# Pole spectra kept in SBUF across all samples, centring in 64-row halves, four weight buffers

**Trace summary.** The page is one execution under the profiler, slowest core; times in us unless marked ns, Lnnn a source line. Parts: engine busy times, 40 slices in busy tenths (PEclk is TensorE's granted clock), DMA queues, the critical chain, the costliest instruction groups (busy, mean ns, idle before and its releaser), DMA issues.

```text
span 962.7 us, 20042 instructions
## 1 busy us (share of the span) xinstructions
PE 818.9 (85%) x7510; PEld 606.4 (63%) x7510; DVE 573.6 (60%) x1157; ACT 506.6 (53%) x1098; POOL 331.0 (34%) x198
## 2 busy tenths in 40 slices
PE   1499999999985555565769999999999999999993
PEld 1499999999983444444556566666656566666551
DVE  5987778876302233333356766677676667767553
ACT  0788889988840111111214555564555646555653
POOL 1233321333000000000003555555655555565665
PEclk9689999999996777777779999999999999999997
DMA  9543533915958889999820535444453534444332
GB/s 370 214 144 133 166 142 139 210 66 51 374 190 309 325 309 399 399 392 399 270 48 2 178 130 198 147 149 162 153 174 132 197 141 151 167 153 150 141 125 109
DMA packets 63875, 187.89 MB, mean 195 GB/s; under 512 B 21276, under 2 KB 43292, under 8 KB 53532
## 3 DMA queue, kind: packets, MB, share of 16 engines
q1 hardware_dynamic: 63838, 187.39, 55.7%
HBM read 145.17 MB, written 42.21 MB: 195 GB/s over the span
## 4 chain that ended last, share of the span: by engine, by line
issue 32%; PE 19%; POOL 17%; ACT 12%; DMA 12%; DVE 6%; SPq 2%; POOLq 0%; ACTq 0%; DVEq 0%
POOL region_x L408 15%; DMA region_s<-spec_x 10%; ACT region_u L702 7%; PE ps L479 6%; ACT region_d L710 5%; PE ps L535 4%; PE ps L441 3%; PE ps L462 2%; DVE gn_st L841 2%; PE ps L547 2%; POOL l_r L400 2%; SPq L293 1%; DVE region_l L964 1%; DVE ln_st L875 1%; DMA region_x<-in_x 1%
## 5 line engine op out<-in xcount | busy, mean ns | idle before, releaser
L400 POOL TENSOR_TENSOR l_r<-l_w,minus_half 128x8 f32<-128x8 f32 x64 | 105.4, 1647 | 459.3 <-DVE l_w L1008 459.2
L702 ACT ACTIVATE region_u<-ps,ln_r 128x128 f32<-128x128 f32 x512 | 168.3, 496 | 11.0 <-DVE ln_r L889 11.0
L408 POOL TENSOR_TENSOR region_x<-region_x,region_u 128x1024 f32<-128x1024 f32 x64 | 151.5, 2367 | 6.5 <-ACT region_x L792 6.5
L993 DVE TENSOR_TENSOR region_x<-ps,region_x 128x1024 f32<-128x1024 f32 x64 | 78.4, 1225 | 115.4 <-PE ps L657 115.4
L386 POOL TENSOR_SCALAR region_x<-region_x,gn_ab 128x1024 f32<-128x1024 f32 x64 | 75.8, 1212 | 162.2 <-DVE gn_ab L868 162.2
L462 PE MATMUL ps<-c_dft,region_u 128*128 128x128 f32 x1024 | 126.3, 280 | 1.2 <-ACT region_u L702 0.9
L778 ACT ACTIVATE region_x<-l_r 128x512 f32<-128x512 f32 x64 | 40.2, 629 | 162.8 <-POOL l_r L400 162.8
L462 PEld LDWEIGHTS ps<-c_dft,region_u 128*128 128x128 f32 x1024 | 121.8, 193 | 2.8 <-ACT region_d L710 1.7
L612 PE MATMUL ps<-region_u,skip_s 128*128 128x512 f32 x256 | 120.6, 594 | 2.0 <-DVE region_u L987 1.7
L754 ACT ACTIVATE region_l<-ps 16x1152 f32<-16x1152 f32 (+1 forms) x32 | 34.2, 1068 | 161.8 <-PE ps L535 161.6
L875 DVE BATCH_NORM_STATS2 ln_st<-ps 128x6 f32<-128x256 f32 x256 | 93.1, 410 | 31.0 <-PE ps L441 30.6
(11 more groups left out here) (64 smaller groups left out, 1150.9 us busy)
## 6 DMA issues: line engine op xcount, KB each, us to landing
region_x<-in_w_spec SPq DMA_DIRECT2D x14, 4224.0 KB, 15.8
region_x<-in_x SPq DMA_DIRECT2D x32, 1024.0 KB, 4.7
region_u<-in_x SPq DMA_DIRECT2D x32, 1024.0 KB, 5.4
out_dram<-region_x SPq DMA_DIRECT2D x64, 512.0 KB, 2.9
spec_x<-region_s SPq DMA_DIRECT2D x32, 132.0 KB, 4.3
region_u<-in_w_spec SPq DMA_DIRECT2D x1, 4224.0 KB, 13.4
region_s<-spec_x SPq DMA_DIRECT2D x16, 264.0 KB, 12.0
region_d<-spec_y SPq DMA_DIRECT2D x14, 264.0 KB
```

What stands on the lines that cost most here:

```text
L400: nc.gpsimd.tensor_tensor(l2_r[i % 2][:, :], l2_w[i % 2][:, :], minus_half[:, :], ALU.pow)\
L408: nc.gpsimd.tensor_tensor(ob[i % 2], r2[i % 2], xb[:, k * STEP:(k + 1) * STEP], ALU.add)\
L702: ins = nc.scalar.activation(u[h][:, :, k * BATCH + t], banks(2 * (k % REGIONS), 2)[:, t * 128:(t + 1) * 128], ACT.Copy, scale=ln_r[k % RE ...
L993: nc.vector.tensor_tensor(rr[i % 2], banks(6 if last else 2, 2), g[i % 4], ALU.add).then_inc(s_r, 1)
```

**Timings so far.**

| what | before |
|---|---|
| median time of 3 runs | 959.86 us |
| the profiled execution: its own time | 964.53 us |
| the profiled execution: span | 962.7 us |
| PE busy | 818.9 us (85%) |
| DVE busy | 573.6 us (60%) |
| ACT busy | 506.6 us (53%) |
| POOL busy | 331.0 us (34%) |
| HBM read, written | 145.17 MB, 42.21 MB |
| weight loads of 4224 KB on region_x, issue to landing | 15.8 us (median of 14) |
| spectra loads of 264 KB, issue to landing | 12.0 us (median of 16) |
| busiest lines of the middle stage | L535 products, L547 centring |

**Task.**

```python
x = x + block(group_norm(x))          # 32 groups of 4 channels

def block(x):
    y = _ln_ch(x, ln1_g, ln1_b)                       # norm over channels
    xf = _sht(y)                                      # DFT over longitude, then Legendre over latitude
    w = w_spec_r + 1j * w_spec_i                      # 128 x 128 x 32 x 32
    yf = jnp.einsum('bihw,oihw->bohw', xf[:, :, :MH, :MW], w)
    y = _isht(pad(yf))                                # back to the grid
    y = y + _conv1x1(x, skip_w, skip_b)
    y = _gelu(y)
    z = _ln_ch(y, ln2_g, ln2_b)
    z = _conv1x1(_gelu(_conv1x1(z, fc1_w, fc1_b)), fc2_w, fc2_b)
    return _gelu(y + z)
```

**Modification.** The pole spectra of all eight samples stay in one SBUF tensor (`region_s`, now 16 x 2 x 33 x 8 floats a partition), in the layout in which the copies out of PSUM leave them: partition 64 r + c/2, with r the real or imaginary part, and c even or odd (e) in the free dimension. `spec_x` is neither written nor read. The centring of a chunk multiplies 64-row halves of that tensor with 64-row halves of the centring matrix: two accumulated products (e = 0, 1) for each r, four instead of two. The chunks are renumbered so that the one with order 0, which has no imaginary weights, comes first. There are four weight buffers. The first four chunks' weights are loaded by quarters of their terms, each as soon as the forward stage has released the memory below it; all later ones are loaded by quarters too, once the product four chunks earlier is done. The terms of a chunk lie on the four column groups of PE in runs of nine, eight, eight and eight, where they were interleaved. Product buffers are four instead of two. ACT issues the product stores, the loads of the inverse Legendre table and the first sample's product loads, which come by four chunks each. The load of x for the tail goes behind the last weights. Two of the inverse slices of sample 0 are ahead of the last product. The loops over chunks are unrolled.

```diff
+SLOT_OF = [j % 4 for j in range(CHUNKS - 1)] + [0]
...
+LANES = ((0, 9), (9, 17), (17, 25), (25, TERMS))
...
-    m = CHUNKS - 1 - j
-    return [(m, 0, MODES - m), (CHUNKS + j, MODES - m, CHUNKS - j)]
-
-
-def build(nc, x, w_spec, dft, legendre, inv_legendre, inv_dft, ident, group_avg, center, one_sht,
+    return [(j, 0, MODES - j), (MODES - 1 - j, MODES - j, j + 1)]
+
+
+def turn_of(j):
...
+    return sum(SLOT_OF[n] == SLOT_OF[j] for n in range(j + 1))
...
-        region_u = sb("region_u", WEIGHTS + PIX)
+        region_u = sb("region_u", 2 * WEIGHTS)
         region_x = sb("region_x", 2 * WEIGHTS)
         region_d = sb("region_d", COMP * C // 2)
         region_l = sb("region_l", 2 * 9 * C)
-        region_s = sb("region_s", 2 * TERMS * (2 * B + 24))
+        region_s = sb("region_s", CHUNKS * 2 * TERMS * B)
+        region_p = sb("region_p", CHUNKS * C)
...
-        x_spec = region_s[:, 0:CHUNKS * 4 * TERMS].rearrange("p (j a s t) -> p j a s t", j=CHUNKS, a=2, s=2)
+        spec = region_s[:, :].rearrange("p (j e b t) -> p j e b t", j=CHUNKS, e=2, b=B)
 
 
         wt = [region[:, at:at + WEIGHTS].rearrange("p (t r o) -> p t r o", t=TERMS, r=2)
-              for region, at in ((region_x, 0), (region_x, WEIGHTS), (region_u, 0))]
+              for region, at in ((region_x, 0), (region_u, 0), (region_x, WEIGHTS), (region_u, WEIGHTS))]
+        xs, ys = [], []
         at = 0
-        xm, xs, ys = [], [], []
         for s in range(2):
-            xm.append(region_s[:, at:at + 2 * B * TERMS].rearrange("p (r k) -> p r k", r=2))
-            at += 2 * B * TERMS
+            xs.append(region_d[:, at:at + TERMS * 24].rearrange("p (t k) -> p t k", k=24))
+            at += TERMS * 24
         for s in range(2):
-            xs.append(region_s[:, at:at + TERMS * 24].rearrange("p (t k) -> p t k", k=24))
-            at += TERMS * 24
-        assert at <= 2 * TERMS * (2 * B + 24)
-        ys = [region_l[:, s * 9 * C:(s + 1) * 9 * C] for s in range(2)]
+            ys.append(region_l[:, s * 9 * C:(s + 1) * 9 * C])
+        for s in range(2):
+            ys.append(region_d[:, at:at + 9 * C])
+            at += 9 * C
...
+        yt = region_p[:, :].rearrange("p (j o) -> p j o", j=CHUNKS)
+        inv_p = region_s[:, 0:CHUNKS * 2 * LAT].rearrange("p (j k) -> p j k", j=CHUNKS)
...
+        def poles_of(s, n):
+
+
+            return spec[:, 2 * n:2 * n + 2, :, bass.ds(s, 1), :].rearrange("p j e b t -> p j e (b t)")
...
-            def store_spectra(p, half):
-                j = slice(half * CHUNKS // 2, (half + 1) * CHUNKS // 2)
-                for done in (s_la, s_dl):
-                    sp.wait_ge(done, POLES // 2 * (2 * p + 2) + POLES // 4 * (half + 1))
-                for r in range(2):
-                    for e in range(2):
-                        sp.dma_start(spec_x[j, e:C:2, r, bass.ts(p, 2), :].rearrange("j c s t -> c j (s t)"),
-                                     x_spec[64 * r:64 * r + 64, j, e, :, :].rearrange("p j s t -> p j (s t)"))\
-                            .then_inc(s_xo, 16)
...
+                for h in range(2):
+                    load_sample(2 * p + 2 + h, h, False)
...
+                for t0, t1 in LANES:
+                    sp.dma_start(wt[SLOT_OF[j]][:, t0:t1, :, :], w_spec[j, :, t0:t1, :, :])\
+                        .then_inc(s_wl[SLOT_OF[j]], 16)
...
-            for half in range(2):
-                store_spectra(PAIRS - 2, half)
-
-            sp.wait_ge(s_tr, (B - 1) * BATCHES)
-            load_weights(0, 0, None)
-            sp.wait_ge(s_dft, (B - 1) * WAVES)
-            load_weights(2, 2, None)
-            sp.wait_ge(s_tr, B * BATCHES)
-            load_weights(1, 1, None)
-            for half in range(2):
-                store_spectra(PAIRS - 1, half)
-            sp.wait_ge(s_xo, 128 * PAIRS + 128)
-            for j in range(2):
-                load_spectra(j, j, True)
...
+            def batches_under(t):
+                return -(-min(t * 2 * C, PIX) // (BATCH * LON))
+
+            def waves_under(t):
+                return -(-min(t * 2 * C, PIX) // (8 * LAT))
+
+            def first_lane(q):
+                t0, t1 = LANES[q]
+                sp.wait_ge(s_tr, (B - 2) * BATCHES + batches_under(t1))
+                sp.dma_start(wt[0][:, t0:min(t1, MODES), 0, :], w_spec[0, :, t0:min(t1, MODES), 0, :])\
+                    .then_inc(s_wl[0], 16)
+                if t1 == TERMS:
+                    sp.dma_start(wt[0][:, MODES, :, :], w_spec[0, :, MODES, :, :]).then_inc(s_wl[0], 16)
+
+            def load_lane(j, q):
+                t0, t1 = LANES[q]
+                if j == 2:
+                    sp.wait_ge(s_tr, (B - 1) * BATCHES + batches_under(t1))
+                else:
+                    sp.wait_ge(s_dft, (B - 2 + j // 2) * WAVES + waves_under(t1))
+                sp.dma_start(wt[SLOT_OF[j]][:, t0:t1, :, :], w_spec[j, :, t0:t1, :, :])\
+                    .then_inc(s_wl[SLOT_OF[j]], 16)
+
+            for q in range(4):
+                first_lane(q)
+            for j, q in ((1, 0), (1, 1), (2, 0), (1, 2), (2, 1), (1, 3), (2, 2), (2, 3)):
+                load_lane(j, q)
+            for q in range(4):
+                load_lane(3, q)
+            for j in range(4, CHUNKS - 1):
+                load_weights(j, j - 4)
+            load_weights(CHUNKS - 1, CHUNKS - 4)
...
             for k in range(LOADS):
                 sp.dma_start(xb[:, k * LOAD:(k + 1) * LOAD], xv[0, :, k * LOAD:(k + 1) * LOAD]).then_inc(s_xb[k], 16)
-            for j in range(3):
-                load_spectra(j + 2, j % 2, False)
-                if j < 2:
-                    load_weights(j + 3, j, j + 1)
-                store_chunk(j, j % 2)
-            with sp.Fori(1, CHUNKS // 2 - 2) as jj:
-                for e in range(2):
-                    j = 2 * jj + 1 + e
-                    load_spectra(j + 2, 1 - e, False)
-                    load_weights(j + 2, e, j + 1)
-                    store_chunk(j, 1 - e)
...
-            load_products(0, 0, CHUNKS - 4, s_yt0)
...
-            def product(j, e, slot, loaded, first, real=0):
-
-                pe.wait_ge(s_wl[slot], 16 * loaded)
+            def product(j):
+
+                e, slot, real = j % 2, SLOT_OF[j], MODES if j == 0 else 0
+                pe.wait_ge(s_wl[slot], 64 * turn_of(j) + (16 if slot == 0 else 0))
                 pe.wait_ge(s_xs, j + 1)
-                if not first:
+                if j >= 2:
                     pe.wait_ge(s_ya, j - 1)
                     pe.wait_ge(s_yd, j - 1)
-                for blk in range((TERMS + 3) // 4):
+                for blk in range(9):
...
+                        for q, (t0, t1) in enumerate(LANES):
+                            t = t0 + blk
+                            if t >= t1 or (r == 1 and t < real):
...
-            def centre(j, e, loaded):
-
-                pe.wait_ge(s_xm[e], 16 * loaded)
-                if not (isinstance(j, int) and j == 0):
+            def centre(j):
+
+                if j >= 1:
                     pe.wait_ge(s_xs, j)
-                for k in range(2):
-                    ins = nc.tensor.matmul(banks(6 + k, 1)[:, 0:B * TERMS], c_center[:, :], xm[e][:, k, :],
-                                           start=True, stop=True)
+                for e in range(2):
+                    for r in range(2):
+                        rows = slice(64 * r, 64 * r + 64)
+                        ins = nc.tensor.matmul(banks(6 + r, 1)[:, 0:B * TERMS], c_halves[rows, e * C:(e + 1) * C],
+                                               spec[rows, j, e, :, :].rearrange("p b t -> p (b t)"),
+                                               start=(e == 0), stop=(e == 1))
                 ins.then_inc(s_cx, 1)
...
+            pe.wait_ge(s_f1, 1)
+            centre(0)
+            for j in range(CHUNKS - 1):
+                centre(j + 1)
+                product(j)
+            pe.wait_ge(s_ip, 32)
+            pe.wait_ge(s_xs, CHUNKS)
+            for i in range(2):
+                inverse_slice(0, i, True)
+            product(CHUNKS - 1)
+            for i in range(2, 4):
+                inverse_slice(0, i, True)
+            pe.wait_ge(s_ya, CHUNKS - 1)
+            pe.wait_ge(s_yd, CHUNKS - 1)
+            for i in range(4, SLICES):
...
-            def copy_product(jj, s, first):
-                j = jj * 2 + s
+            def copy_product(j):
+                e = j % 2
                 act.wait_ge(s_mix, j + 1)
-                if not first:
-                    act.wait_ge(s_yo[s], jj * 64)
+                if j >= 4:
+                    act.wait_ge(s_yo[j % 4], 64 * (j // 4))
                 for q in range(2):
-                    width = (TERMS - q + 3) // 4 * C
-                    ins = nc.scalar.activation(ys[s][32 * q:32 * q + 16, 0:width],
-                                               banks(3 * s, 3)[32 * q:32 * q + 16, 0:width], ACT.Copy)
+                    width = (LANES[q][1] - LANES[q][0]) * C
```

(183 more changed lines are left out.)

23 lines of the change are left out of this document (6 added, 17 removed).

**Predicted.** Transfers bound the middle stage: 57.2 MB at 400 GB/s from 298 to 441 us, last product near 448, first skip product at 470 against 500.80 us, later work unchanged. Sum -30 us: 930 us, range 917 to 945 us.

**After the run.** New time over old: 0.9681, so faster.

The changed kernel takes 930.23 us (median of 4 runs, 929.06 to 930.41) against 960.24 us for the kernel before (4 runs, 959.16 to 961.24). The ratio is 0.9681, 95% interval 0.9666 to 0.9697: 30.0 us less. The two profiled executions have spans of 962.7 and 928.2 us, 34.5 us apart; the one of the kernel before took 964.53 us and lies some 4 us above the median of its kernel, so the traces show a little more than the medians.

A forecast was written before the change was run, and what follows sets the result against it.

The forecast's parts named there:

- transfers bind the stage: Stage between forward transform and first skip product: DMA engines full at 400 GB/s while PE works 25.52 of 40 us.
- count of them: Middle stage after weight load 4 starts: 57.2 MB at 400 GB/s take 143 us, until 441 us.
- the centring: Middle stage on PE: four products instead of two per chunk, taken as 4.2 us for 2.12 us.
- the 11 us that the forecast left: Start of middle stage: forward transform over at 287 us, two centrings and product 0 end, weight load 4 at about 298 us.
- The way from the last product to the first skip product: Start of the tail: 23.7 us before, 22 us left for it, so first skip product at 470 against 500.80 us.
- waiting 11.54 us behind the weights: Middle stage: each pair of chunks waits 11.54 us for spectra behind 4.2 MB of weights in the same queue.
- The store of the last spectra and the reloads: Middle stage: removing the last spectra's store and their reloading takes away 4.3 MB of transfers.
- strongest way to end slower: Middle stage: chunks over 14 us on PE or queues make it 16 x 14 us, about 968 us in all; slower 0.05.

**Why the prediction was right.**

The main cause: the middle stage is bound by its transfers, and the change takes work out of the transfer queues and lets them start earlier. For the changed kernel this is shown by a run: with a quarter of the later weights left out and all engine work kept, it fell by 29.8 us for 12.6 MB, 422 GB/s. For the kernel before it is read from its trace: a DMA share of 1.00 at 395 GB/s over 350 to 466 us. The 34.5 us between the two traces divide as follows, each end read from the traces:

- The first weight load inside the stage moves from 306.38 to 296.86 us: 9.5 us.
- From it until the last weights have landed it is 170.3 us before (until 476.7 us) and 144.3 us after (until 441.1 us): 26.0 us.
- From there to the end of the last product it is 2.6 us before (until 479.3 us) and 5.3 us after (until 446.4 us): 2.7 us lost. The last product is a full one now, where the half-sized one came last before.
- The rest of the way is 0.2 us longer up to the first skip product, and 1.8 us shorter behind it, for which no cause was found.

The 26.0 us are, worked out from windows of the two traces, about 11 us of a hole (from 326 to 346 us the kernel before had a DMA share of 0.54 and moved 3.6 MB, work for 9 us at the rate of the rest; after the change there is no such stretch), about 10 us of bytes (62.1 MB before, 58.3 MB after) and about 5 us of rate (389 GB/s outside the hole before, 404 GB/s after, both over the whole stretch). Only the hole was isolated by a run: with the loads of the spectra moved to another queue, every byte kept, the kernel before took 9 us less, though a slightly higher rate outside the hole (410 against 401 GB/s over 350 to 450 us) is part of that too.

The prediction's claim that transfers bind the stage held. So did its count of them: 12 chunks, product stores and small loads, 57.2 MB at 400 GB/s, to last 143 us; the last weights had landed 144.3 us after the first load was issued. The rate was a little higher (404 GB/s) and the bytes, with the first of the x loads, too (58.3 MB), and the two differences cancel in part. The page "DMA: Bandwidth & Descriptors" of the Trainium skill, section "Where 436 GB/s comes from", gives about 358 GB/s as one core's half of a stack's 716 GB/s and says that this side binds for transfers between HBM and SBUF; here, with the kernel on one core, 416 GB/s passed for 80 us, so the figure is no limit for this kernel. The same section gives a ceiling of 435 GB/s for the fabric; the trace agrees over 20 us windows, the highest of which in this stage is 427 GB/s before (346 to 366 us) and 421 GB/s after, while single 10 us windows of the kernel before read up to 450 GB/s.

The term that was mis-sized is the centring. It was taken to double from 2.12 to 4.2 us with four products of 64 rows for two of 128. It stayed at 2.13 us at the lower clock and 1.16 us at full clock, with 8 instructions where there were 4. Behind the start this changed nothing, since PE is not what binds. At the start two errors met, and that is luck: of the 11 us that the forecast left from the end of the forward transform (287 us) to the first load (298 us), two centrings at 4.2 us are 8.4 us. They took 3.3 us, but the way to the first of them (1.2 us), the eviction between them (1.4 us) and the half-sized product (3.9 us) took 6.5 us where 2.6 us were left. So the load came at 296.9 us, only 1.1 us earlier. The page "TensorEngine Tiling (Array Packing)" of the Trainium skill, section "Available Configurations", lists two independent tiles of 64 rows, and its section "Key Properties" says that tiles operate independently; the trace agrees, as the two halves lie on different rows and 8 instructions take the time of 4.

The way from the last product to the first skip product was read as 23.7 us from a row that ended the second last product; it was 21.5 us. The 22 us left for it were measured as 21.7 us. The two inverse slices ahead of the last product did not shorten it: the way goes through the last product's eviction, its store and its reload, and that store took 4.07 us in place of 2.18 us with the load of x in the queues. What the slices alone are worth was not run.

What the prediction did not have is the hole: near 336 us the kernel before leaves the queues half empty. Its next weight load waits for a product to free the buffer, and ahead of that product stands a centring whose spectra sit behind the weight load before. It described the spectra as waiting 11.54 us behind the weights and then charged only their bytes. The 11.54 us are the time from issue to landing; PE itself waited 79.7 us in 14 waits of 3 to 11 us each. The charge by bytes is fair in the full stretches. Reloads of the old size were put back into nine chunks of the changed kernel: with the centring waiting for each it took 8.6 us more, without these waits 6.0 us more. PE waited 54.4 us in the one and 51.6 us, for weights, in the other, so the waits moved rather than added up. But in the kernel before the same waits opened the hole, and moving these loads to another queue, bytes unchanged, gained 9 us. The forecast still came out, because it worked out the end of the new stage from its bytes and did not subtract shares from the old one.

Two smaller figures of the prediction do not come out. The store of the last spectra and the reloads are 5.4 MB (16 reloads of 264 KB and 8 stores of 132 KB) and not 4.3 MB; its sum does not use them. And 16 chunks of 14 us from 287 us would end at 511 us, some 32 us later than the last product of before, which makes about 990 us and not the 968 us it named for its strongest way to end slower. That way, over 14 us a chunk on PE or on the queues, did not appear: the weights of 12 chunks passed in 144.3 us, 12.0 us each.

The buffers matter by what they hold when the stage begins. With three in place of four the changed kernel took 8.3 us more and its queues stayed full. In the kernel before, a third buffer used throughout closed the hole and gained only 2.7 us. Its last weights were issued 12.2 us earlier, but the spectra of the last two chunks sat deeper behind weights, those of the last chunk, by that edit, behind the last weights of all, and PE waited 6.42 and 2.92 us for them.

Not isolated: the quarters of the first weights, and the order of the chunks with the half-sized one first. What the earlier first load and the half-sized chunk's 2.2 MB, now loaded ahead of the stage, are worth is read from the traces, not from a run of their own. The higher rate goes along with larger packets and with the use of a second queue; neither was tested by itself.

**What to carry to other kernels.**

When the DMA share is 1.0, price a change in megabytes at the rate of the window and work out when the last byte lands; waits of an engine on those transfers are not a cost by themselves. Then look for windows with a share below 1.0, and follow back which small load, stuck behind a large one in the same order of issue, kept a buffer from coming free. Another buffer is worth what it loads ahead of the bound stretch, and part of it can be lost again at the end if the last chunk's small load is issued after the last large one.

**What the runs showed of the hardware.**

The four quarter loads of a chunk are issued in 1.91 us when the queue is empty. With about two chunks in flight the same four take 16.19 us, in the timeline of the changed kernel:

```profile
329.41 16.19 SPq L282 DMA_DIRECT2D region_u<-in_w_spec  x4
```

SP is held in that time and issues nothing else. Whatever else it has to issue comes after. In the kernel before with three buffers in turn, the last load of 128 KB held SP for 9.37 us, and the last chunk's spectra were issued after it.

The rate of full queues rose from 395 to 416 GB/s when the spectra loads went and the product stores became contiguous. Over 350 to 466 us before and 345 to 425 us after:

```profile
DMA packets 8409, 45.83 MB, mean 395 GB/s; under 512 B 916, under 2 KB 6047, under 8 KB 7203
```

```profile
DMA packets 5434, 33.24 MB, mean 416 GB/s; under 512 B 939, under 2 KB 1304, under 8 KB 1752
```

Packets under 2 KB are 72% before and 24% after. But packets are not all of it: in the kernel before with only its spectra loads on another queue the packets stayed as small (72%) and the rate rose as well. Over 350 to 450 us, in the kernel before and in that run:

```profile
DMA packets 7074, 40.08 MB, mean 401 GB/s; under 512 B 768, under 2 KB 4992, under 8 KB 6016
```

```profile
DMA packets 7581, 41.01 MB, mean 410 GB/s; under 512 B 843, under 2 KB 5450, under 8 KB 6503
```

So the cause of the higher rate stays open.

PE's granted clock follows the waits. Over 297 to 322 us of the changed kernel, where products came one after the other, it was 1.00 (2.4 GHz), and the full product at 297.83 us took 4.11 us. After PE began to wait for weights it was 0.72 over 322 to 342 us, between the levels of 2.4 and 1.2 GHz, and the product at 323.61 us took 5.77 us. PE still waited 44.8 us for weights in this stage, so as far as the trace shows the lower clock costs nothing before the last product.
